# Expert relu as one VectorE maximum, with the bias folded into the second bias on the chip

## What was changed

The hidden tile is max(x, -b1), written by VectorE, in place of relu(x + b1). The missing + b1 is made up by adding W2^T b1 to the second bias, by products on the chip behind halves 2 and 4 (`shift`), each followed by one VectorE addition (`fold_shift`). There the warm-up matmuls are left out.

```diff
+SHIFTS = (2, 4)
+        neg_b1 = sb("neg_b1", [P, E * FC])
-        hidb = [sb(f"hidb{s}", [P, F]) for s in range(2)]
+        p_shift = banks[:, 6, :]
...
 # ScalarE, expert tile
-                if lives(i, j, 1):
-                    n, slot, _ = tile_at(i, j, 1)
-                    act.wait_ge(S["t_hidb"], n + 1)
-                    wait_for(act, S["t_y"], n - 1)
-                    act.activation(hid[slot % 2][:, :], hidb[slot % 2][:, :], ACT.Relu).then_inc(S["t_hidr"], 1)
 # ScalarE, m == 0
                     act.activation(b1[:, :], p_b1, ACT.Copy).then_inc(S["b1_ok"], 1)
+                    act.activation(neg_b1[:, :], p_b1, ACT.Copy, scale=-1.0).then_inc(S["neg_ok"], 1)
 # VectorE, expert tile
-                    wait_for(dve, S["t_hidr"], n - 1)
-                    bias = b1[:, bass.ds(expert(1) * FC, FC)].unsqueeze(2).to_broadcast([P, FC, P])
-                    dve.tensor_tensor(hidb[slot % 2][:, :].rearrange("p (c n) -> p c n", c=FC),
-                                      p_hid[slot % 2].rearrange("p (c n) -> p c n", c=FC), bias, ALU.add)\
-                       .then_inc(S["t_hidb"], 1)
+                    wait_for(dve, S["t_y"], n - 1)
+                    floor = neg_b1[:, bass.ds(expert(1) * FC, FC)].unsqueeze(2).to_broadcast([P, FC, P])
+                    dve.tensor_tensor(hid[slot % 2][:, :].rearrange("p (c n) -> p c n", c=FC),
+                                      p_hid[slot % 2].rearrange("p (c n) -> p c n", c=FC), floor, ALU.max)\
+                       .then_inc(S["t_hidr"], 1)
...
+            def fold_shift(part):
+                dve.wait_ge(S["ld_b"], 16)
+                dve.wait_ge(S["shift_d"], part + 1)
+                now = b2[:, part * 512:part * 512 + 512]
+                dve.tensor_tensor(now, p_shift, now, ALU.add).then_inc(S["shift_ok"], 1)
...
                 run_at(m, familiarity)
+                if m in SHIFTS:
+                    fold_shift(SHIFTS.index(m))
                 run_at(m + 1, norm_clamp)
...
 # TensorE
             def ema_sims(u):
                 wait_for(pe, S["fam_d"], u)
+                wait_for(pe, S["shift_ok"], sum(m < u for m in SHIFTS))
...
+            def shift(part):
+                pe.wait_ge(S["fam_d"], SHIFTS[part] + 1)
+                if part == 0:
+                    pe.wait_ge(S["ld_w2"], 16)
+                    pe.wait_ge(S["b1_ok"], 1)
+                for e in range(E // 2):
+                    for c in range(FC):
+                        at = (E // 2 * part + e) * FC + c
+                        ins = pe.matmul(p_shift[:, e * D:e * D + D], b1[:, at:at + 1].to_broadcast([P, P]),
+                                        w2[:, at * D:at * D + D], start=(c == 0), stop=(c == FC - 1))
+                ins.then_inc(S["shift_d"], 1)
...
                 run_at(m, ema_sims)
+                if m in SHIFTS:
+                    shift(SHIFTS.index(m))
                 router_at(m, router)
                 if m < HALVES - 1:
-                    run_at(m, lambda _: keep_warm(WARM[m % 2]))
+                    run_at(m, lambda _: keep_warm(WARM[m % 2] if m not in SHIFTS else 0))
```

More of the change, by code:

```diff
@@ L225, in build @@
         p_y = [banks[:, a, 0:D] for a in (4, 5)]
-        names = """ld_c ld_wmod ld_small ld_ema ld_w1 ld_w2 ld_b ld_b1 dummy_out pads_out b1_T b1_ok
+        names = """ld_c ld_wmod ld_small ld_ema ld_w1 ld_w2 ld_b ld_b1 shift_d shift_ok neg_ok dummy_out pads_out b1_T b1_ok
             pool_own consts ema_sq ema_ss ema_cl ema_rn ema_n c_T c_exp c_sil mod_raw mod4_ok mod_ps mod_sb
@@ L233, in build @@
             gg_d cnt0_d cnt0_ok tab0_own table0_d cnt_d pad_at_d tab_own table_d
-            t_h2T t_h2s t_w1s t_hid t_hidb t_hidr t_y t_y1 t_y2 t_fin put_turn""".split()
+            t_h2T t_h2s t_w1s t_hid t_hidr t_y t_y1 t_y2 t_fin put_turn""".split()
         S = {n: sem(n) for n in names}
@@ L1007, in _ @@
             dve.wait_ge(S["ld_b"], 16)
-            dve.wait_ge(S["b1_ok"], 1)
+            dve.wait_ge(S["neg_ok"], 1)
+            dve.wait_ge(S["shift_ok"], len(SHIFTS))
             early = early_steps(dve, tile_step)
@@ L1182, in tile_step @@
                     pe.wait_ge(S["t_h2s"], n + 1)
-                    wait_for(pe, S["t_hidb"], n - 1)
+                    wait_for(pe, S["t_hidr"], n - 1)
                     for c in range(FC):
```

## The program it belongs to

```python
h = layernorm(x) * (1 + ca) + sa
x = x + ga * attn(h, ...)            # gelu, similarities to the past, gate
h = layernorm(x) * (1 + cb) + sb
gates = one_hot(argmax(probs)) * probs
h1 = relu(einsum('bsd,edf->besf', h, W1) + b1[:, None, :])
y = einsum('besf,efd->besd', h1, W2) + b2[:, None, :]
x = x + gb * einsum('bse,besd->bsd', gates, y)
```

## The kernel as it stood

| | |
|---|---|
| median of 3 runs | 255.3 us (255.13 to 255.43) |
| span of the profiled execution, first to last instruction | 250.5 us |
| PE busy | 188.2 us (75%) |
| VectorE (DVE) busy | 177.1 us (71%) |
| ScalarE (ACT) busy | 137.1 us (55%) |
| GpSimd (POOL) busy | 137.5 us (55%) |
| VectorE busy from 60 to 90 us | 26.15 of 30 us |
| TensorE busy from 200 to 245 us | 38.82 of 45 us |
| mean granted TensorE clock | 0.900 |

### Its profile

The page is one execution under the profiler, slowest core; times in us unless marked ns, Lnnn a source line. Parts: engine busy times, 40 slices in busy tenths (PEclk is TensorE's granted clock), DMA queues, the critical chain, the costliest instruction groups (busy, mean ns, idle before and its releaser), DMA issues.

```text
span 250.5 us, 4660 instructions
## 1 busy us (share of the span) xinstructions
PE 188.2 (75%) x1113; PEld 139.2 (56%) x1114; DVE 177.1 (71%) x610; ACT 137.1 (55%) x386; POOL 137.5 (55%) x155
## 2 busy tenths in 40 slices
PE   1790469869898498989775345989989898989940
PEld 0140244435456254556444334878989898989930
DVE  3640336998899969798999374987878787878750
ACT  2320848576767586857482182266656565656610
POOL 8330433565747489886847757735363535353540
PEclk9999999995999959965999575599999999999995
DMA  5979711111202021221104913694343435353200
GB/s 151 304 242 330 225 43 43 42 43 44 78 7 82 4 97 42 104 66 63 66 32 150 294 54 128 235 306 138 122 132 113 136 99 143 110 153 97 65 2 0
DMA packets 22729, 28.72 MB, mean 115 GB/s; under 512 B 3210, under 2 KB 18352, under 8 KB 22712
## 3 DMA queue, kind: packets, MB, share of 16 engines
q1 hardware_dynamic: 16280, 15.32, 20.6%
q0 software_dynamic: 3296, 8.46, 9.4%
q10 hardware_dynamic: 3136, 4.75, 6.2%
HBM read 17.08 MB, written 11.89 MB: 116 GB/s over the span
## 4 chain that ended last, share of the span: by engine, by line
PE 36%; DVE 18%; ACT 13%; POOL 12%; issue 11%; ACTq 5%; DMA 2%; POOLq 1%; DVEq 0%; SPq 0%
PE banks L1193 13%; PE banks L1185 13%; ACT xn L547 5%; ACTq L657 4%; POOL expert_rows L484 4%; PE banks L1134 4%; ACT junk L583 3%; DVE rows L793 3%; POOL rstd L442 2%; PE banks L1178 2%; POOL h L458 2%; DVE mx L773 2%; POOL rows L462 2%; DMA wmod<-in_L_wmod 2%; ACT mods L564 1%
## 5 line engine op out<-in xcount | busy, mean ns | idle before, releaser
L521 POOL DMA_INDIRECT out_x<-ob,tok x39 | 38.3, 982 | 42.8 <-DVE ob L924 41.0
L1134 PE MATMUL banks<-onT 128*128 128x512 f32 (+3 forms) x96 | 44.8, 602 | 5.8 <-DVE mx L773 3.8
L1185 PE MATMUL banks<-h2s,w1s 128*128 128x128 f32 x312 | 44.2, 288 | 0.0
L1193 PE MATMUL banks<-w,hid 128*128 x312 | 42.5, 280 | 1.9 <-ACT hid L644 1.9
L484 POOL DMA_INDIRECT expert_rows<-rows,pos x32 | 33.7, 1052 | 13.7 <-issue 7.9
L644 ACT ACTIVATE hid<-hidb 128x512 f32<-128x512 f32 x39 | 24.6, 630 | 30.3 <-DVE hidb L912 30.2
L1185 PEld LDWEIGHTS banks<-h2s,w1s 128*128 128x128 f32 x312 | 40.4, 202 | 0.3
L1193 PEld LDWEIGHTS banks<-w,hid 128*128 128x128 f32 x312 | 38.7, 195 | 2.4 <-issue 2.3
L912 DVE TENSOR_TENSOR hidb<-banks,b 128x512 f32<-128x512 f32 x39 | 26.9, 691 | 8.1 <-PE banks L1185 6.4
L1134 PEld LDWEIGHTS banks<-onT 128*128 128x128 f32 x96 | 18.7, 227 | 20.3 <-issue 11.0
L773 DVE TENSOR_REDUCE mx<-banks 128x1 f32<-128x128 f32 (+7 forms) x32 | 24.0, 751 | 6.3 <-PE banks L1136 5.9
(11 more groups left out here) (173 smaller groups left out, 332.5 us busy)
## 6 DMA issues: line engine op xcount, KB each, us to landing
tb<-expert_rows SPq DMA_DIRECT2D x39, 194.0 KB, 2.4
xa<-in_L_attn_x SPq DMA_DIRECT2D x8, 256.0 KB, 2.7
xr<-in_L_attn_x SPq DMA_DIRECT2D x8, 256.0 KB, 2.7
w<-in_L_ffn_W ACTq DMA_DIRECT2D x1, 2048.0 KB, 9.2
expert_rows<-pad_row SPq DMA_DIRECT2D x8, 194.0 KB, 3.9
expert_rows<-pad_row SPq DMA_DIRECT2D x1, 1358.0 KB, 7.1
out_x<-ob,tok POOLq DMA_INDIRECT x39, 2.3
b<-in_L_ffn_b ACTq DMA_DIRECT2D x1, 512.0 KB, 16.1
```

Of the source, the lines that this page charges most:

```text
L521: pool.indirect_dma_start(out_rows, bass.IndirectOffsetOnAxis(ap=tok[slot][:, :], axis=0), ob[slot][:, :], None, bounds_check=last_row, oo ...
L1134: ins = pe.matmul(p_sim[t % 2][:, c:c + w], mine, onT[:, c:c + w], start=True, stop=not last)
L1185: ins = pe.matmul(p_hid[slot % 2][:, c * P:(c + 1) * P], w1s[slot % 2][:, c * P:(c + 1) * P], h2s[slot % 2][:, :], start=True, stop=True)
L1193: ins = pe.matmul(p_y[slot % 2], hid[slot % 2][:, c * P:(c + 1) * P], w2[:, bass.ds(expert(2) * (FC * D) + c * D, D)], start=(c == 0), sto ...
```

## A guess before measuring

The prediction took the expert loop to be bound by TensorE, not by the merged operations. It summed 255.3 + 9 (folds) + 3 (clock) - 1.5 (expert loop gain) to about 265.5 us, range 258 to 272.

## Measured

The edit cost 1.5% of the run time.

The changed kernel took 258.72 us (median of 4 executions, 256.9 to 259.65) beside 255.37 us of the kernel before: a ratio of 1.0154, 95% interval 1.0088 to 1.0220. It is slower, but by 3.35 us in the medians (1.54%, some 3.9 us, by the ratio) where some 10 us were forecast. Executions of one and the same kernel differ by some microseconds: the spans recorded for the kernel before ran from 250.4 to 254.4 us. The profile of before, with 250.5 us, is one of its shortest and the profile after, 257.6 us, one of its longest (255.1 to 257.9), so the two traces lie 7.1 us apart. Sums over stages are read from these single traces, verdicts from ratios.

A forecast was written before the change was run, and what follows sets the result against it.

The forecast's parts named there:

- the gain in the expert tiles: Expert loop: writing max(x, -b1) straight into the hidden tile saves 1 to 1.9 us; the sum takes 1.5 us.
- the loss in the front: Halves 2 and 4, ahead of the expert tiles: 9 us for the two folds and 3 us for the clock.
- Slower, by a fold on the path: Halves 2 and 4: products and addition delay the norm clamp, 8.5 to 9.3 us; slower by over 0.2% given 0.91.
- The counter-case: After the folds: later waits on GpSimd and DMA absorb both stalls, 253.5 us; faster by over 0.2% given 0.06.
- VectorE's waiting and adding: Ahead of the norm clamp: products about 3.6 us, addition about 0.7 us; half 2 loses about 4.2 us, half 4 as much.
- The clock as a second loss: After each fold: TensorE idles some 3.5 us, then runs at half clock; 0 to 3 us per half, 3 together.
- The low clock at the second products: Fold behind half 4: if its clock is low, that half loses about 5 us instead of about 4.2.
- The bound: Expert loop: idle time waiting for the finished hidden tile, 1.9 us over 39 tiles, limits what the merged operation can save.

## Afterwards

### Why the prediction was right about the side and wrong about the size

The fold is what the change adds to the front: products that make W2^T b1 behind halves 2 and 4, each time with one VectorE addition. The main cause of the slowdown is where that addition stands. VectorE works in order and stood 4.00 and 5.78 us for the products, right ahead of the norm clamp, the operation from which the unit normalisation, the transposes and the similarities of the next half follow; TensorE then idled 3.7 us and went on at the lower clock. With the expert tile left as it was and only the fold added, the kernel took 263.25 us, a ratio of 1.0368. With the same products and VectorE's addition moved to the end of its step, which takes away the wait and the idle together, the whole change took 250.82 us, ratio 0.9835, instead of 258.72 us, ratio 1.0154. That the measured loss is only 1.5% has a second cause: the shorter way to the hidden tile alone gave 1.67% (ratio 0.9833).

The forecast was a change of 10 us and the measured one is 3.35 us, so two terms of the sum were off, both to the same side, by 2.7 us each: the gain in the expert tiles, forecast at 1.5 us, measured 4.2 us by the ratio, and the loss in the front, forecast at 12 us, measured 9.3 us (7.3 to 11.3) by the ratio of the fold alone. The rest lies within the intervals. (The terms as written add up to 265.8 us, which the prediction rounds to 265.5.)

- **Slower, by a fold on the path.** Forecast, and right. The counter-case, that later waits would absorb the stalls, did not come: from the last familiarity to the first product with W2 it is 23.8 us before and 23.9 us after. The prediction put VectorE's waiting and adding at 9 us for both folds (8.5, or 9.3 if the clock is low at the second); with the warm-up matmuls (whose results nobody reads) put back behind the products, which leaves the wait alone, the two steps kept 7.35 us over the kernel before.
- **The clock as a second loss.** Forecast at 3 us, because TensorE would idle some 3.5 us ahead of the next transposes. It idled 3.70 and 3.74 us, and the warm-up matmuls put back returned 4.8 us in the trace and brought the ratio from 1.0154 to 0.9998. The mechanism was right; the 3 us taken were too low, inside the 0 to 6 us named. The low clock at the second products was foreseen too, at 0.8 us; it cost 1.8 us there (5.62 instead of 3.84).
- **The front together.** Forecast at 12 us. The two steps in the traces lost 12.1 us, the whole front 11.3 us from the first to the last familiarity (10.7 us with the fold alone). The ratio of the fold alone says 9.3 us (7.3 to 11.3), so as a cost of the kernel the term was some 2.7 us too high. How much of that is the short profiled execution of before stays open.
- **What the expert loop can gain: the step that failed.** The prediction read the waits for the finished hidden tile, 1.9 us over 39 tiles, as the bound on what the merged operation could save, and took 1.5 us. The expert tiles got 5.5 us shorter in the trace, and the maximum without the fold made the kernel 4.2 us faster, with 4.4 us in the tiles of its trace. The bound was wrong because it counted only idle time that ends with the hidden tile's semaphore. The same trace had 4.0 us of idle ahead of the tile transposes, in six turns of the loop, put down to "issue" and not to any wait; the prediction left them where they were. They went with the relu: up to 0.8 us per turn before, no pause after. With ScalarE's 0.63 us per tile put back beside the maximum, where nobody waits for it, 0.19 us of such pauses remained, so it is in the main the earlier tile and not the freer ScalarE. With the fold beside the maximum the tiles took another 1.1 us less (77.8 and 76.7 us), for a reason that stays open.
- **Why an earlier tile removes a pause at the turn.** The last wait that TensorE meets in a turn is that for the hidden tile, ahead of the products with W2. Before, at the turn that ends at 210.90 us, the relu ended at 208.83 us (its start 208.20 plus 0.63) and the products that read it started at 209.06, 0.23 us later. After, at the turn that ends at 207.84 us, VectorE's maximum ended at 205.96 us (205.27 plus 0.69) and its products started at 206.86, 0.90 us later. The relu of before and the maximum of after:

```profile
208.20 0.63 ACT L644 ACTIVATE hid<-hidb 128x512 f32<-128x512 f32 x1 [0.59 <-DVE hidb L912]
...
205.27 0.69 DVE L910 TENSOR_TENSOR hid<-banks,neg_b 128x512 f32<-128x512 f32 x1
```

What stays the same is the time from the finished tile to the transpose behind the turn: 2.07 to 2.14 us at the four turns inside the loop, in the kernel before (there 1.7 to 1.8 us where the loop is entered and left), with the maximum alone and with ScalarE's work put back beside it, although the products start 0.23 us behind the tile in the first and 0.90 us in the other two. So the turn follows the tile and not the end of the products, and a tile that is ready some 0.7 us sooner before its products lets the turn pass while they still run. (In the kernels with the fold this time is shorter, 1.87 to 1.96 us in the changed one; why is not known.) What TensorE does in these 2 us is not seen in the records; that it is the turn's branch and table reads is argued, not shown. The Trainium skill, "Perfetto Trace Analysis", Sequencer Loop, says that the sequencer, which reads an engine's instructions, pushes engine instructions into a queue, where they wait for their semaphores, while control instructions start executing in microcode. The trace agrees in so far as the pause went when the tile came sooner; the queue itself is not seen in the records, and how deep it is was not tried.
- **The range.** 258 to 272 us around 265.5 held the measured 258.72 only at its edge. A sum of 255.4 + 9.3 - 4.2 = 260.5 us from the two parts run alone comes near it.

### What to carry to other kernels

An addition of 0.7 us cost 4 to 6 us where VectorE, which works in order, met it ahead of its producer; putting the reader at the end of the step made the same work nearly free, a ratio of 0.9835 instead of 1.0154. Before bounding a gain by the waits that end with the changed tile, look at the pauses that the profile puts down to "issue" at loop turns: here a tile ready 0.7 us sooner ahead of its products hid them all. And where a stall leaves TensorE idle, filler matmuls in that gap are worth trying: here they were worth 1.6% of the time (ratio 1.0154 without, 0.9998 with).

### What the runs showed of the hardware

The turn of a loop cost TensorE up to 0.8 us, and six turns 4.0 us, when the tile of its last products was ready 0.23 us before they ran; with the tile ready 0.90 us ahead there was no pause in the changed kernel, and one of 0.19 us with ScalarE's work put back beside the maximum alone. TensorE at the lower clock was no matter of one place: the same 32 product records took 3.84 us at the first fold and 5.62 us at the second of one execution, 6.44 us at the first fold with VectorE's addition moved, and the recorded spans of the unchanged kernel varied from 250.4 to 254.4 us.
